# A fused adaLN, masked attention-like product and routed expert kernel: mask loaded first, batch 0's modulation rows spread by one-hot products, four banks for the second transposes

## The chip, the cores and the metric

The kernel runs on one core of one Trainium2 chip. The metric is the device time of one execution in microseconds (us). Most executions agree within 0.3%.

## The reference

`L0_attn_x` (called x) has 4 batches of 256 rows with 512 columns. A modulation vector per batch, `silu(c) @ wmod`, is cut into six rows of 512: sa, ca, ga, sb, cb, gb. What is computed, cut to what matters:

```python
mod = (_silu(L0_c) @ L0_wmod).reshape(4, 6, 1, -1)
sa, ca, ga, sb, cb, gb = (mod[:, 0], mod[:, 1], mod[:, 2], mod[:, 3], mod[:, 4], mod[:, 5])
ga = (2 * (ga >= 0) - 1) * jnp.maximum(jnp.abs(ga), 0.25)     # gb likewise
h = _layernorm(x) * (1 + ca) + sa
attn = jnp.einsum('ds,td->st', w1, w2) * sparse_mask
y = jax.nn.gelu(jnp.einsum('bds,st->bdt', h, attn) + b2, approximate=False)
x = x + ga * y
h = _layernorm(x) * (1 + cb) + sb
# routed experts: logits = h @ gate_w.T, the best 2 of 32, softmax over the two,
# out[t] = sum over the two of weight * (expert_w[e] @ h[t] + expert_b[e])
x = x + gb * out
```

## The kernel before, in words

The 1,024 rows of x lie in eight tiles n = 0 to 7 of 128 rows, two tiles ("a pair") per batch. Products with fp32 accuracy are made of three fp32r products: every operand is split into a high part (a ScalarE cast) and a low part (a VectorE subtraction), and `product` (L1162) issues hi x hi, hi x lo and lo x hi for each of four chunks of the contraction. Five engines run their own streams, written out by hand: the order of the work is the order of the calls in the code of each engine, and semaphores (`wait_ge`, `then_inc`) order the engines against each other. A wait holds all that is behind it on its engine.

Ahead of the expert loop the kernel does this:

1. SP asks for w1 and w2 (two halves each), x of batch 0, the constants, the row b2, then modulation weights ("units" 2 to 6, 1 MB each, `load_unit`), the mask in four pieces (`load_mask`), the other batches of x and the gate, in the order of L344 to L372. Behind them stand the stores and broadcasts of the rows SB and CB, the first experts' weights, and per tile `store_h2` and `reload` (L378 to L401).
2. TensorE makes the product of w1 and w2 in four slices c (`attn_rest`, L1255); VectorE multiplies each by the mask (`mask_attn`), ScalarE casts it (`attn_cast`), VectorE takes the low part (`attn_lo_part`).
3. Each modulation row is a job of TensorE (`mod_row`, L1170) into one of two PSUM banks, read by ScalarE (`read_row`). The 512 values of a batch lie on four partitions of `row_of[n]`. SA and CA are turned into columns (`mod_columns`, `read_col`). GA, SB and CB are needed along all partitions, in the tile `bc`: the row is stored to DRAM (`store_row`, L319) and loaded back with a stride of zero (`broadcast_row`, L323), batch 0 first, then batches 1 to 3. GA is bounded first, by POOL (`bound_ga`, L1037).
4. Per pair b: VectorE takes statistics (`first_stats`), POOL makes the reciprocal root in four small operations (`first_rstd`), ScalarE normalises (`norm_rows`), TensorE transposes (`transposes`), ScalarE modulates and casts (`modulate`, `pair_cast`), VectorE takes the low part (`ht_lo_part`).
5. Per tile n: TensorE makes `attention(n)` (L1201, twelve products and one for the bias b2, L1213), ScalarE the Gelu (`gelu`), VectorE multiplies by GA and adds x (`add_attn`, L714), POOL the mean (`second_mean`), ScalarE the squares (`squares`), POOL the root (`second_rstd`), VectorE scales with CB and SB (`scale_rows`, L734), TensorE transposes into one of two PSUM banks (`transposes2`, L1215), ScalarE copies (`copy_h2t`), TensorE makes 32 logits into the same bank (`logits`), VectorE picks the best two (`pick`, and `pick_hot` per pair).
6. VectorE and TensorE work out the slot of each row (`ranks`, `place_rows`, `hot_rows`, `table`), POOL gathers rows by indirect DMA, and the loop over the 32 experts begins. After it the rows are scattered, weighted, added and stored.

A bank of `transposes2` is free when the pick of the tile two before has read its logits:

```python
if n < 2:
    pe.wait_ge(ht_ready, 3 * NC)
else:
    pe.wait_ge(logits_read, n - 1)
```

## Time and profile before

| what | value |
|---|---|
| three runs | 253.46, 253.83, 253.99 us, median 253.83 |
| the profiled execution | 251.85 us, its span 249.9 us |
| mean granted TensorE clock | 0.864 |
| PE, PEld busy | 188.3 us (75%), 137.2 us (55%) |
| DVE, ACT, POOL busy | 177.8 us (71%), 145.9 us (58%), 129.8 us (52%) |
| moved by DMA | 67.08 MB, mean 268 GB/s |
| start of the loop's first expert product | 111.06 us from the span's start |

PE is TensorE's matmuls, PEld its weight loads, DVE is VectorE, ACT is ScalarE, POOL is GpSimd, SP the engine that only issues DMAs here. Each row of a timeline gives start and length in us from the start of the span, and in brackets how long its engine had been idle and what released it. L1165 is a line of the kernel. Names of tiles are cut at a digit (h2 is h, mod_rows keeps its name). The profile is of one execution; its times are its own, and the median of the runs stands beside them only as a sum.

### The profile page before, as it was taken

How to read it: one execution, taken by the hardware profiler on the slowest of the kernel's cores; microseconds unless marked ns; L12 is line 12 of the kernel's file. 1: busy time of each engine (PE TensorE's matmuls, PEld its weight loads, DVE VectorE, ACT ScalarE, POOL GpSimd, SP SyncE). 2: the span in 40 equal slices, each digit the busy share in tenths (PEclk: the TensorE clock that was granted, in tenths of full speed). 3: DMA queues.
4: the chain of work that ended last, by engine and by line, in shares of the span. 5: the costliest groups of instructions: out<-in, count | busy, mean ns of one | idle time of the engine just before them, and what ended most of it. 6: DMA issues, size and time to landing. Idle time of an engine off the chain costs nothing.

```text
span 249.9 us, 3534 instructions
## 1 busy us (share of the span) xinstructions
PE 188.3 (75%) x1042; PEld 137.2 (55%) x1042; DVE 177.8 (71%) x273; ACT 145.9 (58%) x228; POOL 129.8 (52%) x136
## 2 busy tenths in 40 slices
PE   0599594769996686649999999999999999920000
PEld 0488482557784685437677676776776767600000
DVE  0745904664787657855799899798998997626992
ACT  3535638446544370116899798898997988503400
POOL 0030651522233141588768797888887642753770
PEclk9999998679999655559999999999999999985555
DMA  5999959997687480289899999999997521139932
GB/s 153 362 364 387 386 148 312 367 414 328 245 281 288 142 325 0 62 282 315 306 352 345 383 360 346 371 348 368 374 366 265 201 65 33 36 101 394 344 132 84
DMA packets 20586, 67.08 MB, mean 268 GB/s; under 512 B 3612, under 2 KB 4124, under 8 KB 16348
## 3 DMA queue, kind: packets, MB, share of 16 engines
q1 hardware_dynamic: 15848, 56.22, 62.0%
q0 software_dynamic: 4400, 9.52, 11.8%
q10 hardware_dynamic: 324, 1.18, 1.6%
q8 instruction: 6, 0.10, 0.2%
q14 instruction: 8, 0.07, 0.1%
HBM read 60.34 MB, written 10.75 MB: 284 GB/s over the span
## 4 chain that ended last, share of the span: by engine, by line
PE 55%; DMA 14%; DVE 11%; issue 7%; SPq 5%; ACT 4%; POOL 3%; POOLq 0%; DVEq 0%
PE ps_m L1167 12%; PE ps_m L1165 12%; PE ps_m L1166 12%; DMA raw<-in_wmod 5%; PE ps_t L1347 5%; DMA attn_hi<-h_rows,slot_at 3%; PE ps_y L1364 3%; SPq L354 2%; DVE raw L986 2%; DMA bc<-mod_rows 2%; PE ps_y L1165 2%; PE ps_t L1229 2%; PE ps_y L1166 2%; PE ps_y L1167 2%; DMA raw<-y_rows 1%
## 5 line engine op out<-in xcount | busy, mean ns | idle before, releaser
L684 DVE TENSOR_TENSOR w_lo<-raw,w_hi 128x1024 fp32r<-128x1024 f32 x56 | 70.9, 1285 | 13.5 <-ACT w_hi L454 13.3
L454 ACT CAST w_hi<-raw 128x1024 fp32r<-128x1024 f32 x56 | 57.2, 1052 | 6.7 <-DMA raw<-in_w 2.9
L1165 PE MATMUL ps_m<-w_hi,ht_hi 128*96 128x512 f32 x128 | 52.4, 409 | 0.0
L1167 PE MATMUL ps_m<-w_hi,ht_lo 128*96 128x512 f32 x128 | 50.7, 396 | 0.0
L1166 PE MATMUL ps_m<-w_lo,ht_hi 128*96 128x512 f32 x128 | 50.6, 395 | 0.0
L1167 PEld LDWEIGHTS ps_m<-w_hi,ht_lo 128*96 128x96 f32 x128 | 20.9, 163 | 8.9 <-issue 0.2
L1165 PEld LDWEIGHTS ps_m<-w_hi,ht_hi 128*96 128x96 f32 x128 | 21.0, 164 | 6.9 <-issue 0.3
L1166 PEld LDWEIGHTS ps_m<-w_lo,ht_hi 128*96 128x96 f32 x128 | 21.0, 164 | 6.7 <-issue 0.2
L890 DVE TENSOR_TENSOR ht_lo<-ps_t,ht_hi 128x384 fp32r<-128x384 f32 x32 | 17.7, 552 | 7.1 <-ACT ht_hi L607 4.3
L1078 POOL DMA_INDIRECT attn_hi<-h_rows,slot_at x14 | 17.2, 1228 | 7.5 <-DVE slot_at L866 3.8
L1082 POOL DMA_INDIRECT y_rows<-g,slot_at x14 | 15.7, 1125 | 5.8 <-issue 4.6
L1093 POOL TENSOR_TENSOR xs<-xs,h 128x512 f32<-128x512 f32 x8 | 15.3, 1909 | 5.6 <-DVE h L908 5.5
L607 ACT CAST ht_hi<-ps_t 128x384 fp32r<-128x384 f32 x30 | 14.3, 478 | 5.7 <-PE ps_t L1347 5.7
L1033 POOL TENSOR_SCALAR rstd<-square 128x1 f32<-128x1 f32 x8 | 4.5, 568 | 23.5 <-ACT act L506 23.4
L1155 POOL TENSOR_TENSOR xs<-xs,raw 128x512 f32<-128x512 f32 x7 | 11.9, 1695 | 8.3 <-DVE raw L989 8.3
L718 DVE TENSOR_TENSOR act<-act,bc 128x512 f32<-128x512 f32 x8 | 5.5, 691 | 15.0 <-DMA bc<-mod_rows 9.8
L684 DVE TENSOR_TENSOR w_lo<-bc,w_hi 128x1024 fp32r<-128x1024 f32 x12 | 14.3, 1214 | 1.2 <-ACT w_hi L454 1.2
L502 ACT ACTIVATE act<-ps_y 128x512 f32<-128x512 f32 x8 | 4.8, 595 | 17.8 <-PE ps_y L1213 17.8
L1078 POOL DMA_INDIRECT attn_lo<-h_rows,slot_at x12 | 13.1, 1092 | 3.7 <-issue 3.7
L1082 POOL DMA_INDIRECT y_rows<-y_more,slot_at x9 | 11.1, 1228 | 7.3 <-ACT y_more L612 5.3
L1165 PE MATMUL ps_y<-attn_hi,w_hi 128*128 128x512 f32 x24 | 11.1, 463 | 4.6 <-DVE w_lo L709 4.6
L1021 POOL TENSOR_SCALAR rstd<-mv 128x2 f32<-128x2 f32 x4 | 1.9, 480 | 23.1 <-DVE mv L693 23.0
(167 smaller groups left out, 400.9 us busy)
## 6 DMA issues: line engine op xcount, KB each, us to landing
raw<-in_wexp SPq DMA_DIRECT2D x26, 1024.0 KB, 9.4
raw<-in_wmod SPq DMA_DIRECT2D x6, 1024.0 KB, 12.9
bc<-in_wexp SPq DMA_DIRECT2D x6, 1024.0 KB, 10.1
raw<-y_rows SPq DMA_DIRECT2D x8, 512.0 KB, 7.3
xs<-in_x SPq DMA_DIRECT2D x4, 512.0 KB, 12.6
h_rows<-h SPq DMA_DIRECT2D x8, 256.0 KB, 2.2
out<-xs SPq DMA_DIRECT2D x8, 256.0 KB, 2.4
bc<-mod_rows SPq DMA_DIRECT2D x2, 768.0 KB, 9.0
```

The costliest lines, as they stand in the source:

```text
L454: s.copy(w_hi[:, u % 2, c, :], slot3(slot)[:, c, :]).then_inc(hi_ready, 1)
L607: s.copy(column_part(ht_hi, k), gathered_t(k)).then_inc(xt_hi_done, 1)
L684: d.tensor_tensor(w_lo[:, j % 2, c, :], slot3(slot)[:, c, :], w_hi[:, j % 2, c, :].bitcast(F32), ALU.subtract).then_inc(lo_ready, 1)
L890: d.tensor_tensor(column_part(ht_lo, k), gathered_t(k), column_part(ht_hi, k).bitcast(F32), ALU.subtract).then_inc(xt_lo_done, 1)
L1078: q7.indirect_dma_start(ring_g[s], None, h2_rows, bass.IndirectOffsetOnAxis(ap=at, axis=0), bounds_check=T - 1, oob_is_err=False).then_inc ...
L1082: q7.indirect_dma_start(y_rows, bass.IndirectOffsetOnAxis(ap=at, axis=0), rows, None, bounds_check=K * T - 1, oob_is_err=False).then_inc(d ...
L1093: q7.tensor_tensor(xs[:, n, :], xs[:, n, :], bias_row, ALU.add).then_inc(bias_added, 1)
L1155: q7.tensor_tensor(xs[:, n, :], xs[:, n, :], raw[:, n, 0:D], ALU.add).then_inc(out_ready, 1)
L1165: t_.matmul(out_, l_hi(c), r_hi(c), start=(c == 0), stop=False)
L1166: t_.matmul(out_, l_hi(c), r_lo(c), start=False, stop=False)
L1167: ins = t_.matmul(out_, l_lo(c), r_hi(c), start=False, stop=(c == NC - 1 and not more))
L1347: ins = t_.transpose(gathered_t(u % 2)[:, c, :], ring_g[u % RING][:, c * P:(c + 1) * P], ident[0:S, 0:S])
```

## The change

It does these things:

- SP asks for all four mask pieces ahead of units 2 to 4, and for expert 0's weights ahead of the stores of SB and CB.
- Batch 0 of GA, SB and CB no longer goes through DRAM. A new job of TensorE, `spread`, multiplies a one-hot column of the identity, repeated 128 times, with `row_of[n]`, four products of 128 columns into one bank; ScalarE copies the bank into `bc` (`read_spread`). Only batches 1 to 3 are still broadcast by DMA. There are eleven PSUM jobs instead of eight.
- GA is bounded by VectorE (`bound_gain(GA, 0)`, which GB had already) instead of POOL.
- Batch 0's modulation is shared: ScalarE makes tile 0, VectorE tile 1 (`modulate_second`).
- `attention(0)` starts without the low parts and takes them last; the other tiles start with the bias product. The bias row and its selector fill 128 partitions instead of 64.
- `transposes2` uses four banks from n = 4 on (`row_bank`), and `copy_h2t` four buffers.
- A Gelu of a small tile, overwritten later, stands ahead on ScalarE, so that its table is loaded there.
- The orders of ScalarE, VectorE, POOL and TensorE are laid anew.

```diff
-ROW = {GA: 4, SB: 5, CB: 6, GB: 7}
+ROW = {GA: 4, SB: 6, CB: 7, GB: 10}
+SPREAD = {GA: 5, SB: 8, CB: 9}
...
+        def row_bank(n):
+            return 2 + n % 2 if n < 4 else n % 4
...
+            for c in range(NC):
+                load_mask(c)
             load_unit(2)
             load_unit(3)
-            load_mask(0)
-            load_mask(1)
+            load_unit(4)
             load_x(1)
-            load_mask(2)
-            load_mask(3)
-            load_unit(4)
...
+            sp.wait_ge(lo_ready, 2 * SPLIT)
+            load_expert(0, 0)
             for n in (SB, CB):
                 sp.wait_ge(m_read, ROW[n] + 1)
                 store_row(sp, n)
-            sp.wait_ge(lo_ready, 2 * SPLIT)
-            load_expert(0, 0)
-            for b0, b1 in ((0, 1), (1, NB)):
-                for n in (SB, CB):
-                    sp.wait_ge(mod_stored[n], 16)
-                    broadcast_row(sp, n, b0, b1)
             load_unit(FIRST - 1)
+            for n in (SB, CB):
+                sp.wait_ge(mod_stored[n], 16)
+                broadcast_row(sp, n, 1, NB)
...
+            def read_spread(n):
+                read_m(SPREAD[n], bc[:, n, 0, :], ps_m[:, SPREAD[n] % 2, :])
...
+            def modulate_second():
+                v.wait_ge(t_done, PAIR)
+                v.wait_ge(m_read, COL_CA + 1)
+                rows = pair_rows[0].rearrange("p (t c m) -> p c t m", t=PAIR, c=NC)
+                for c in range(NC):
+                    d.tensor_scalar(rows[:, c, 1:2], pair_ps[0][:, 1:2, c * P:(c + 1) * P], mod_col[:, 1, c, 0:1],
+                                    mod_col[:, 0, c, 0:1], ALU.mult, ALU.add).then_inc(ht_second_ready, 1)
...
             def add_attn(n):
                 v.wait_ge(gelu_done, n + 1)
-                v.wait_ge((mod_landed if n < PAIR else rest_landed)[GA], 16)
+                if n < PAIR:
+                    v.wait_ge(m_read, SPREAD[GA] + 1)
+                else:
+                    v.wait_ge(mod_landed[GA], 16)
...
+            attn_lo_part(3)
+            modulate_second()
             ht_lo_part(0)
-            attn_lo_part(3)
+            bound_gain(GA, 0)
+            first_stats(1)
             first_stats(2)
             add_attn(0)
             first_stats(3)
+            add_attn(1)
             ht_lo_part(1)
-            add_attn(1)
...
             first_rstd(0)
             first_rstd(1)
-            bound_ga()
             p.wait_ge(gains_ready, 1)
             store_row(p, GA)
-            p.wait_ge(mod_stored[GA], 16)
-            broadcast_row(p, GA, 0, 1)
-            broadcast_row(p, GA, 1, NB)
             first_rstd(2)
             second_mean(0)
+            p.wait_ge(mod_stored[GA], 16)
+            broadcast_row(p, GA, 1, NB)
+            second_rstd(0)
             first_rstd(3)
-            second_rstd(0)
...
+            def spread(n):
+                pe.wait_ge(m_read, SPREAD[n] - 1)
+                if n == GA:
+                    pe.wait_ge(gains_ready, 1)
+                for q in range(NC):
+                    ins = t_.matmul(ps_m[:, SPREAD[n] % 2, q * P:(q + 1) * P],
+                                    ident[:, q * QUAD:q * QUAD + 1].broadcast_to([P, P]), row_of[n],
+                                    start=True, stop=True)
+                ins.then_inc(m_done, 1)
...
             def transposes2(n):
                 pe.wait_ge(h2_ready, n + 1)
                 if n < 2:
                     pe.wait_ge(ht_ready, 3 * NC)
+                elif n < 4:
+                    pe.wait_ge(logits_read, n - 1)
+                elif n < 6:
+                    pe.wait_ge(ht_ready, 4 * NC)
                 else:
-                    pe.wait_ge(logits_read, n - 1)
+                    pe.wait_ge(logits_read, n - 3)
...
             mod_row(2, ROW_SA)
-            mod_row(3, ROW_CA)
             transposes(0)
             transposes(1)
+            attn_rest(3)
+            mod_row(3, ROW_CA)
...
             mod_row(4, ROW[GA])
             attention(0)
+            spread(GA)
             mod_row(5, ROW[SB])
+            attention(1)
             mod_row(6, ROW[CB])
             transposes(2)
             transposes(3)
-            attention(1)
+            spread(SB)
+            spread(CB)
             transposes(4)
             transposes(5)
             attention(2)
+            attention(3)
             transposes(6)
             transposes(7)
-            attention(3)
             transposes2(0)
```

Where the engines' orders move, three places matter here. On **POOL**, after `first_rstd(1)`. Before (L1044 is the last operation of `bound_ga`, L321 and L324 the store and the broadcasts of GA, L1021 to L1024 `first_rstd`, L1028 `second_mean`, L1033 and L1034 `second_rstd`):

```order
L321 DMA mod_rows<-bc 4x32x128
L324 DMA bc<-mod_rows 128x512
L324 DMA bc<-mod_rows 128x1536
L1021 TENSOR_SCALAR rstd<-mv 128x2
L1022 TENSOR_TENSOR rstd<-rstd,half 128x2
L1023 TENSOR_TENSOR less_mean<-mv,rstd 128x2
L1024 TENSOR_SCALAR less_mean<-less_mean 128x2
L1028 TENSOR_SCALAR less_mean2<-sum2 128x1
L1021 TENSOR_SCALAR rstd<-mv 128x2
L1022 TENSOR_TENSOR rstd<-rstd,half 128x2
L1023 TENSOR_TENSOR less_mean<-mv,rstd 128x2
L1024 TENSOR_SCALAR less_mean<-less_mean 128x2
```

and now (L327 the store, L332 the broadcast of batches 1 to 3, L1055 to L1058 `first_rstd`, L1062 `second_mean`, L1067 and L1068 `second_rstd`):

```order
L327 DMA mod_rows<-bc 4x32x128
L1055 TENSOR_SCALAR rstd<-mv 128x2
L1056 TENSOR_TENSOR rstd<-rstd,half 128x2
L1057 TENSOR_TENSOR less_mean<-mv,rstd 128x2
L1058 TENSOR_SCALAR less_mean<-less_mean 128x2
L1062 TENSOR_SCALAR less_mean2<-sum2 128x1
L332 DMA bc<-mod_rows 128x1536
L1067 TENSOR_SCALAR rstd2<-square2 128x1
L1068 TENSOR_TENSOR rstd2<-rstd2,half 128x1
L1055 TENSOR_SCALAR rstd<-mv 128x2
L1056 TENSOR_TENSOR rstd<-rstd,half 128x2
L1057 TENSOR_TENSOR less_mean<-mv,rstd 128x2
```

`second_mean(0)` moved ahead of the broadcast, and `second_rstd(0)` ahead of `first_rstd(3)`; `second_mean(1)` stands behind all of them in both.

On **ScalarE**, from Gelu of tile 0. Before (L502 `gelu`, L458 and L465 the reads of SB and CB, L476 `norm_rows`, L485 `modulate`, L493 `pair_cast`, L506 `squares`):

```order
L502 ACTIVATE act<-ps_y 128x512
L458 COPY bc<-ps_m 128x128
L465 ACTIVATE bc<-ps_m 128x128
L476 ACTIVATE norm<-xs,less_mean,rstd 128x512 x2
L485 ACTIVATE y_more<-ps_t,mod_col 128x2x128 x4
L493 CAST w_hi<-y_more 128x1024
L502 ACTIVATE act<-ps_y 128x512
L506 ACTIVATE act,square2<-xs,less_mean2 128x512
L485 ACTIVATE norm<-ps_t,mod_col 128x2x128 x4
L493 CAST w_hi<-norm 128x1024
```

and now (L514 `gelu`, L463 and L470 reads, of 512 columns `read_spread`, L484 `norm_rows`, L495 `modulate`, L505 `pair_cast`, L518 `squares`):

```order
L514 ACTIVATE act<-ps_y 128x512
L463 COPY bc<-ps_m 128x512
L463 COPY bc<-ps_m 128x128
L484 ACTIVATE y_more<-xs,less_mean,rstd 128x512 x2
L518 ACTIVATE act,square2<-xs,less_mean2 128x512
L514 ACTIVATE act<-ps_y 128x512
L470 ACTIVATE bc<-ps_m 128x128
L484 ACTIVATE norm<-xs,less_mean,rstd 128x512 x2
L463 COPY bc<-ps_m 128x512 x2
L518 ACTIVATE act,square2<-xs,less_mean2 128x512
L495 ACTIVATE y_more<-ps_t,mod_col 128x2x128 x4
```

`gelu(1)` and both `squares` moved ahead of `modulate(1)` (the tile y_more), and two `read_spread` came in there.

On **VectorE**, in the tail. Before (L753 and L754 `pick(3)`, L760 to L766 `pick_hot(1)`, L745 and L747 `scale_rows(7)`):

```order
L753 MAX top<-ps_t 128x8
L754 MAX_INDEX top_at<-top,ps_t 128x8
L760 CAST top_e<-top_at 128x2x2
L761 TENSOR_TENSOR hot<-cst,top_e 128x2x64
L764 TENSOR_TENSOR prod<-hot 128x64
L766 TENSOR_TENSOR before<-before,prod 128x32 x2
L745 SCALAR_TENSOR_TENSOR h2<-xs,less_mean2,bc 128x512
L747 SCALAR_TENSOR_TENSOR h2<-h2,rstd2,bc 128x512
```

and now (L784 and L785 `pick`, L776 and L778 `scale_rows(7)`, L791 to L797 `pick_hot(1)`):

```order
L784 MAX top<-ps_t 128x8
L785 MAX_INDEX top_at<-top,ps_t 128x8
L776 SCALAR_TENSOR_TENSOR h2<-xs,less_mean2,bc 128x512
L778 SCALAR_TENSOR_TENSOR h2<-h2,rstd2,bc 128x512
L791 CAST top_e<-top_at 128x2x2
L792 TENSOR_TENSOR hot<-cst,top_e 128x2x64
L795 TENSOR_TENSOR prod<-hot 128x64
L797 TENSOR_TENSOR before<-before,prod 128x32 x2
```

`scale_rows(7)` moved ahead of `pick_hot(1)`.

## Rows read from the trace of the kernel before

**Rows 1.** Windows view, 111 to 218 us: length, busy us (instructions) per engine, PEclk, DMA, GB/s

```profile
111.00:218.00 107.00, 107.00 (x519) 73.29 (x517) 92.25 (x97) 89.46 (x130) 79.30 (x64) 0.99 0.80 286
```

**Rows 2.** Chain of waits in order of time: start us, us, what

```profile
32.08 3.04 DMA mod_rows<-bc
...
72.06 0.23 PE ps_y L1167
72.29 0.43 PE ps_y L1213
```

**Rows 3.** Timeline of DVE: start us, us, line, operation, [idle before <- releaser]

```profile
19.75 1.37 DVE L700 TENSOR_TENSOR h<-ps_t,g 128x512 f32<-128x512 f32 x2 [4.22 <-DMA g<-in_maskt]
...
40.99 0.69 DVE L718 TENSOR_TENSOR act<-act,bc 128x512 f32<-128x512 f32 x1 [9.78 <-DMA bc<-mod_rows]
...
42.33 0.69 DVE L692 BATCH_NORM_STATS2 stats<-xs 128x6 f32<-128x512 f32 x1
...
43.95 1.19 DVE L709 TENSOR_TENSOR w_lo<-y_more,w_hi 128x1024 fp32r<-128x1024 f32 x1
```

**Rows 4.** Timeline of PE, attention(0), attention(2) and what follows

```profile
29.74 0.47 PE L1165 MATMUL ps_y<-attn_hi,ht_hi 128*128 128x512 f32 x1 [1.87 <-DVE attn_lo L704]
...
45.19 0.80 PE L1165 MATMUL ps_y<-attn_hi,w_hi 128*128 128x512 f32 x1 [4.63 <-DVE w_lo L709]
...
52.36 1.97 PE L1198 MATMUL ps_t<-cst,bc 128*128 128x128 f32 x8 [2.09 <-ACT bc L476]
...
58.48 0.47 PE L1165 MATMUL ps_y<-attn_hi,w_hi 128*128 128x512 f32 x1
```

**Rows 5.** Timelines of PE, then DVE, in the tail, 83 to 94 us

```profile
88.89 1.09 PE L1222 MATMUL ps_t<-cst,h 128*128 128x128 f32 x4 [0.69 <-DVE top_at L754]
...
91.33 0.99 PE L1237 MATMUL ps_m<-prod,cst 128*128 128x192 f32 x2
...
83.47 0.75 DVE L745 SCALAR_TENSOR_TENSOR h<-xs,less_mean,bc 128x512 f32<-128x512 f32 x1
...
88.24 0.20 DVE L753 MAX8 top<-ps_t 128x8 f32<-128x32 f32 x1 [2.82 <-PE ps_t L1229]
...
90.02 1.23 DVE L684 TENSOR_TENSOR w_lo<-raw,w_hi 128x1024 fp32r<-128x1024 f32 x1
93.00 0.56 DVE L776 TENSOR_TENSOR norm<-ps_m,hot 128x384 f32<-128x384 f32 x1 [1.76 <-PE ps_m L1238]
```

**Rows 6.** Timeline of PE, an fp32 product of 512 columns in the loop

```profile
121.33 1.12 PE L1364 MATMUL ps_y<-bc 32*128 32x512 f32 x2
```

**Rows 7.** Timeline of ACT, batch 1 and gelu(7)

```profile
39.76 1.90 ACT L485 ACTIVATE y_more<-ps_t,mod_col 128x256 f32<-128x256 f32 x4
...
42.70 0.59 ACT L502 ACTIVATE act<-ps_y 128x512 f32<-128x512 f32 x1
43.19 0.71 ACT L506 ACTIVATE act<-xs,less_mean 128x512 f32<-128x512 f32 x1
...
77.42 0.60 ACT L502 ACTIVATE act<-ps_y 128x512 f32<-128x512 f32 x1 [2.90 <-PE ps_y L1213]
```

**Rows 8.** POOL's first two rstd operations by line (ns min/median/max), then its timeline

```profile
L1021 POOL TENSOR_SCALAR rstd<-mv x4: 219/293/1113, 14.6 to 44.1; 128x2 f32<-128x2 f32 x4
...
L1022 POOL TENSOR_TENSOR rstd<-rstd,half x4: 719/864/1123, 15.0 to 45.3; 128x2 f32<-128x2 f32 x4
...
32.08 0.99 POOL L321 DMA_DIRECT2D mod_rows<-bc  x1 [0.31 <-POOL bc L1044]
...
44.11 1.11 POOL L1021 TENSOR_SCALAR rstd<-mv 128x2 f32<-128x2 f32 x1 [1.39 <-DVE mv L693]
...
51.69 0.72 POOL L1033 TENSOR_SCALAR rstd<-square 128x1 f32<-128x1 f32 x1 [3.67 <-ACT act L506]
52.49 0.58 POOL L1034 TENSOR_TENSOR rstd<-rstd,half 128x1 f32<-128x1 f32 x1
```

**Rows 9.** DMA issues: operation, queue, count, KB each, median us to landing

```profile
bc<-mod_rows POOLq DMA_DIRECT2D x1, 768.0 KB, 9.8
```

More of the change, by code:

```diff
@@ L232, in adaln_moe @@
         mod_landed = [sem(f"mod_landed{n}") for n in range(4)]
-        rest_landed = [sem(f"rest_landed{n}") for n in range(3)]
         attn_done = sem("attn_done")
@@ L510, in copy_h2t @@
                 a.wait_ge(t2_done, n + 1)
[L511 to L513 removed]
+                if n >= NC:
+                    a.wait_ge(logits_done, n - NC + 1)
+                s.copy(g[:, n % NC, :], ps_t[:, row_bank(n), :]).then_inc(h2t_ready, 1)
             def expert_hi(i, u, h):
@@ L533, in attn_cast @@
                 s.copy(attn_hi[:, c, :], h2[:, c % 2, :]).then_inc(attn_hi_done, 1)
+            s.activation(mod_col[:, 0], c_raw[:], ACT.Gelu)
             a.wait_ge(b2_landed, 16)
@@ L545, in _ @@
             modulate(0)
-            attn_cast(2)
             pair_cast(0)
             read_row(ROW[GA], row_of[GA])
-            attn_cast(3)
+            gelu(0)
+            read_spread(GA)
+            read_row(ROW[SB], row_of[SB])
             norm_rows(2)
             norm_rows(3)
-            gelu(0)
-            read_row(ROW[SB], row_of[SB])
+            squares(0)
+            gelu(1)
             read_row_plus_1(ROW[CB], row_of[CB])
@@ L556, in _ @@
             norm_rows(5)
+            read_spread(SB)
+            read_spread(CB)
+            squares(1)
             modulate(1)
             pair_cast(1)
-            gelu(1)
-            squares(0)
             modulate(2)
             pair_cast(2)
-            gelu(2)
-            squares(1)
             norm_rows(6)
             norm_rows(7)
+            gelu(2)
             gelu(3)
             squares(2)
-            copy_h2t(0)
             modulate(3)
             pair_cast(3)
+            squares(3)
+            copy_h2t(0)
             gelu(4)
-            squares(3)
+            squares(4)
             copy_h2t(1)
+            gelu(5)
+            squares(5)
+            copy_h2t(2)
             read_row(ROW[GB], row_of[GB])
-            gelu(5)
-            squares(4)
-            copy_h2t(2)
             gelu(6)
-            squares(5)
+            squares(6)
             copy_h2t(3)
             gelu(7)
-            squares(6)
             copy_h2t(4)
@@ L812, in _ @@
             attn_lo_part(0)
-            first_stats(1)
             mask_attn(2)
@@ L844, in _ @@
             pick(3)
+            scale_rows(7)
             pick_hot(1)
-            scale_rows(7)
             pick(4)
@@ L1160, in _, with product @@
             t_ = nc.tensor
-            def product(out_, l_hi, l_lo, r_hi, r_lo, chunks=range(NC), more=False):
+            def product(out_, l_hi, l_lo, r_hi, r_lo, chunks=range(NC), onto=False):
                 for c in chunks:
-                    t_.matmul(out_, l_hi(c), r_hi(c), start=(c == 0), stop=False)
+                    t_.matmul(out_, l_hi(c), r_hi(c), start=(c == 0 and not onto), stop=False)
                     t_.matmul(out_, l_hi(c), r_lo(c), start=False, stop=False)
-                    ins = t_.matmul(out_, l_lo(c), r_hi(c), start=False, stop=(c == NC - 1 and not more))
+                    ins = t_.matmul(out_, l_lo(c), r_hi(c), start=False, stop=(c == NC - 1))
                 return ins
@@ L1208, in attention @@
                 m = slice((n % 2) * P, (n % 2 + 1) * P)
-                product(ps_y[:, n % 2, :], lambda c: pair_hi[b][:, c, m], lambda c: pair_lo[b][:, c, m],
-                        lambda c: attn_hi[:, c, :], lambda c: attn_lo[:, c, :], more=True)
+                out_ = ps_y[:, n % 2, :]
                 if n == 0:
-                    pe.wait_ge(b2_ready, 2)
-                t_.matmul(ps_y[:, n % 2, :], b2_pick[:], b2_rows[:], start=False, stop=True).then_inc(y_done, 1)
+                    for c in range(NC):
+                        t_.matmul(out_, pair_hi[b][:, c, m], attn_hi[:, c, :], start=(c == 0), stop=False)
+                    pe.wait_ge(attn_lo_done, NC)
+                    for c in range(NC):
+                        t_.matmul(out_, pair_hi[b][:, c, m], attn_lo[:, c, :], start=False, stop=False)
+                    pe.wait_ge(b2_ready, 2)
+                    t_.matmul(out_, b2_pick[:], b2_rows[:], start=False, stop=False)
+                    pe.wait_ge(ht_lo_done, 1)
+                    for c in range(NC):
+                        ins = t_.matmul(out_, pair_lo[b][:, c, m], attn_hi[:, c, :], start=False,
+                                        stop=(c == NC - 1))
+                else:
+                    t_.matmul(out_, b2_pick[:], b2_rows[:], start=True, stop=False)
+                    ins = product(out_, lambda c: pair_hi[b][:, c, m], lambda c: pair_lo[b][:, c, m],
+                                  lambda c: attn_hi[:, c, :], lambda c: attn_lo[:, c, :], onto=True)
+                ins.then_inc(y_done, 1)
             def transposes2(n):
@@ L1296, in _ @@
             logits(1)
+            mod_row(7, ROW[GB])
             attention(6)
```

68 lines of the change are left out of this document (34 added, 34 removed).

## The prediction, made before the changed kernel was run

> **What bounds the kernel now.** I read the windows by stage first: from 111 to 218 us TensorE is busy for 107.00 of 107.00 us [rows 1]. That is the expert loop. The change touches nothing in it, so time can only come from the 111 us ahead of it, and every microsecond by which the loop starts earlier should come off the end. Next I read the chain of waits over those 111 us [rows 2]: the bounded gain row of GA goes out to DRAM (3.04 us) and comes back spread over the partitions, and only then does VectorE make batch 0's first attention row, at 40.99, after 9.78 us idle [rows 3]. Third, the TensorE order [rows 4]: attention(2) starts cold at 45.19 after 4.63 us idle (its first matmul 0.80 us, that of attention(0) 0.47), and attention(3) waits behind the transposes of rows 6 and 7, which begin at 52.36 after 2.09 us. Last, the tail [rows 5]: scale_rows(7) begins at 83.47, but its transposes run only at 88.89, released by a pick (the same PSUM bank), VectorE waits 2.82 us for logits, and place_rows comes at 93.00. From there to the loop nothing changes, so I forecast the moment of place_rows.
>
> **Part by part, on the clock of this trace.**
>
> *Start and batch 0.* The masks go ahead of the modulation loads, so VectorE's 4.22 us wait for a mask at 19.75 [rows 3] goes. What is late next is TensorE: slice 3 of the attention product now stands behind SA's product and two transposes, the CA product behind that, and the column reads behind CA. I estimate pair_cast(0) done at 29.35 and attention(0) started at 29.4; before it started at 29.74 [rows 4]. Its first eight products need no low part, so ht_lo(0), 1.19 us like the next one [rows 3], lies beside them. Rows end at about 32.75. Worth nearly nothing by itself. The Gelu table moves into ScalarE's early wait for the bias row, and ended before beside attention(0): nothing. The bias row is now 128 partitions instead of 64, some 130 KB more in a full load queue, covered by that same wait.
>
> *Gain and spread.* On VectorE the bound is four operations on a quarter of the columns of the 0.69 us ones [rows 3], so between 0.17 and 0.69 each; I take 0.3 for a quarter with its fixed part, 1.25 in all: from 30.6 to 31.85 (at worst 1.5 later, and POOL with it). Then first_stats(1) and (2), 1.62 each [rows 3]: 35.1. The spread row: four fp32 products of 128 columns after attention(0). No such product is in the trace. A 512-column fp32 product takes 1.05 us for its two instructions (1.12 merged) [rows 6], so a quarter of it 0.26 and four 1.05, which I take, as that stretch has a granted clock of 0.99 [rows 1] and attention(0) just ahead of the spread is quick as well. At best a product costs half of a transposed tile's 0.25 in the slow row of eight at 52.36 [rows 4], 0.5 for four; at worst as much as a 192-column one late in the trace, 0.8 each from 91.33 [rows 5], 3.2. With 1.05 they end at 33.8, and a copy like Gelu's 0.59 [rows 7] ends at 34.4. VectorE is not free sooner, so add_attn(0) starts at 35.1 instead of 40.99: **5.9 us earlier**. At 3.2 it would start at 36.6. SB and CB cost two more spreads, done on TensorE at 41.8, and two copies on ScalarE, done at 42.7, beside the waits below; at 3.2 each they would hold ScalarE until 46.7 and cost 3.5 of the gain.
>
> *What is late next: POOL.* All of it now follows stats(1), which VectorE ends at 33.5. A chain first_rstd is 1.6 us at the least and 2.8 at the most, by the extremes of its first two operations (0.22 to 1.11, 0.72 to 1.12) [rows 8]. In POOL's order: first_rstd(1) to 35.2; the store's issue (0.31 and 0.99) to 36.5; first_rstd(2) to 38.2; second_mean(0), 0.25, to 38.45; the wait for the store, in DRAM at 38.5 if it takes 3.04 again [rows 2]; the broadcast's issue, 0.6, to 39.2; second_rstd(0), 1.3 [rows 8], needing squares(0) at 39.35, to 40.7; first_rstd(3), 2.2 (the middle), to 42.9; second_mean(1) to 43.2. ScalarE has squares(1) ahead of modulate(1): 0.70 from 43.25 [rows 7]. Then modulate(1) and pair_cast(1), 2.94 from 39.76 to 42.70 in the row [rows 7], end at 46.9, and ht_lo(1) at 48.1. Before, ht_lo(1) ended at 45.14 [rows 3]. So attention(2) starts **3.0 later** than before, at 48.15.
>
> The 2.2 rests on a collision. In the trace POOL's first operation at 44.11 took 1.11 us where the shortest took 0.22, beside ht_lo(1) at 43.95 on VectorE, and one at 51.69 took 0.72 [rows 3, 8]. The Trainium skill, "SBUF — State Buffer", section "Who interferes with whom", says that a VectorE instruction with two SBUF inputs and a GpSimd instruction that reads SBUF exclude each other for the whole instruction. That speaks against this change, which puts add_attn(1) beside first_rstd(3). By it the chain would take the long 2.8, and the sum would be 0.6 less gain; the rows agree with it where they show both.
>
> *Attention(2) to (4).* TensorE has been idle since about 42.7, longer than before the cold start, so I keep its 5.1 us (45.19 to the Gelu behind it) less the bias step. The bias product, now with 128 rows, costs 0.43 in the chain against 0.23 for the others [rows 2]; I take 0.23 (gain 0.20 a row tile, between 0 and 0.30). Attention(2) ends at 53.05, attention(3) follows at once with 13 x 0.23 = 3.05 and ends at 56.1. Transposes 6 and 7 (1.0) and transposes2(0) (0.5) lead to attention(4) at 57.6 against 58.48 [rows 4]: **0.9 earlier**. So of 5.9 the POOL and ScalarE queues take back 5.
>
> *Rows 4 to 7.* Here the work on TensorE is a fixed sequence, 18.9 us from attention(4) to gelu(7) at 77.42 [rows 4, 7], less 4 x 0.20: gelu(7) at 75.7, **1.7 earlier**. add_attn(7) follows 0.64 later as now; its 1.42, second_mean(7) and squares(7) without the wait behind second_rstd(6), then 1.3 for the root: 80.3. scale_rows(7) now stands ahead of pick_hot(1) and ends at 81.85; before, it ran from 83.47 to 85.0: **3.15 earlier**.
>
> *Tail.* With four banks transposes2(6) and (7) no longer wait for picks 4 and 5. What is late next is VectorE: two picks and two pick_hots, 2 x 1.78 (88.24 to 90.02) [rows 5], to 85.4, then ranks on TensorE, 1.67 from 91.33 to place_rows: 87.1 against 93.00 [rows 5]. **5.9 earlier**, of which 2.75 is the tail.
>
> **Sum.** -5.9 (spread) + 5.0 (POOL, ScalarE queue, cold TensorE) - 0.8 (bias product) - 1.45 (squares(7), order of scale_rows(7)) - 2.75 (banks) = -5.9 us. The profiled execution took 251.85 us, span 249.9, so it would take 245.95; the median of the runs is 253.83, 2.0 above the profiled one, and I take the difference from the median: **247.9 us**. With first_rstd(3) at 2.8 or 1.6 and the bias step at 0 or 0.30 on six row tiles it loses 1.8 or gains 1.2: this case runs from 246.7 to 249.7, and to 251.4 with the spread products at their worst.
>
> **Rivals.**
> 1. *The store holds POOL (slower).* Everything on POOL stands behind mod_stored[GA], and expert 0's 1 MB now lies in the load queues ahead of it. If the store lands not after 3.04 but after 9.8, as the 768 KB broadcast on the same queue did [rows 9], squares(1), modulate(1) and all behind move by 6.8: -5.9 + 6.8 = +0.9, 254.7 us. It decides from 8.9 us. For it: a fuller load queue. Against: it is 64 KB, and 3.04 is what it took before. 7%.
> 2. *Four banks free nothing.* If TensorE's last transposes and logits, with ScalarE's expert casts between the copies, are as late as now, the tail's 2.75 is lost: 250.7 us. For it: the 2.82 us wait for logits [rows 5]. Against: the release named is a pick, not a copy. 13%.
> 3. *The queue takes less back.* If first_rstd(3) is short (0.6) and attention(2) runs as attention(0) did after 1.87 us idle [rows 4] (3.05 instead of 4.9): -8.35, 245.5 us. For it: squares(1) need not wait if POOL is quick. Against: my idle gap is 5 us. 18%.
> 4. *Both ends cancel*, within 0.5 us of no change: 4%.
>
> **The numbers.** Forecast 58%, the rivals 13, 18, 7 and 4. Faster by over 0.2% (0.5 us, about what a measurement of this kernel can tell from no change): 58 + 13 + 18 = 89%. The same 4, slower 7. The range 244.9 to 251.4 takes in the forecast's own range, rival 2 and rival 3 and leaves out the other two and the far ends, about 2 in 10.
>
> **What would show it.** Right: add_attn(0) near 35 with no DMA behind it; squares(1) near 43, waiting for POOL's mean; ht_lo(1) some 3 us later than before; attention(3) directly behind attention(2); scale_rows(7) ahead of pick_hot(1), and VectorE without an idle stretch from there to the ranks; place_rows some 6 us earlier; the loop as long as before. Wrong: POOL waiting for mod_rows beyond 39, attention(4) later than 58.5, logits still waiting for picks, or a loop that is longer by what its start gained (then weights would bound it).

## The result, and the profile after

| what | kernel before | changed kernel |
|---|---|---|
| first comparison, 4 runs each | 253.91 us median (253.46 to 254.25) | 246.56 us median (245.82 to 246.83) |
| ratio, 95% interval | | 0.971 (0.968 to 0.973) |
| repeated in a later group (17 and 6 runs) | 251.73 (249.36 to 256.00) | 247.17 (246.68 to 247.32) |
| ratio, 95% interval | | 0.984 (0.980 to 0.988) |
| the profiled execution, its span | 251.85, 249.9 | 245.82, 243.9 |
| first expert product | 111.06 | 105.19 |

The prediction was 247.9 us. The changed kernel is faster by 1.2 to 3.2% (the two intervals taken together), and by 6.0 us (2.4%) between the two profiled executions, where 5.9 were forecast. The executions of the kernel before spread by 2 to 3% within one group, far more than the 0.3% named at the start, and each ratio goes by the faster executions of both kernels alone.

The loop first, which was to be as long as before [rows 1]. The windows view of the changed kernel, 105 to 212 us:

```profile
105.00:212.00 107.00, 107.00 (x520) 73.43 (x518) 92.26 (x97) 89.44 (x130) 79.27 (x64) 0.99 0.80 286
```

TensorE is again busy for 107.00 of 107.00 us, the loop takes 106.67 us from its first to its last product in both kernels, and it starts 5.87 us earlier. So the whole gain lies ahead of it. TensorE's timeline of the changed kernel (start us, us, line, operation, [idle before <- releaser]; L1249 is attention(0), L1211 a spread, L1260 the bias product, now first in every other tile, L1276 transposes2, L1291 the ranks), to hold against [rows 4 to 6]:

```profile
28.80 1.67 PE L1249 MATMUL ps_y<-attn_hi,ht_hi 128*128 128x512 f32 x4 [2.02 <-ACT ht_hi L505]
...
33.44 1.06 PE L1211 MATMUL ps_m<-bc,cst 128*128 128x128 f32 x8
...
48.10 0.80 PE L1260 MATMUL ps_y<-b_rows,b_pick 128*128 128x512 f32 x1 [4.72 <-DVE w_lo L734]
...
53.51 0.40 PE L1260 MATMUL ps_y<-b_rows,b_pick 128*128 128x512 f32 x1
...
57.73 0.48 PE L1260 MATMUL ps_y<-b_rows,b_pick 128*128 128x512 f32 x1
...
82.38 1.11 PE L1276 MATMUL ps_t<-cst,h 128*128 128x128 f32 x4
...
85.77 0.98 PE L1291 MATMUL ps_m<-prod,cst 128*128 128x192 f32 x2 [0.73 <-DVE before L797]
```

Attention(2) starts 2.91 later than before, attention(3) follows it at once, attention(4) is 0.75 earlier, and the transposes of tile 7 no longer wait for a pick. From attention(2) to attention(4) it took 13.29 us before and takes 9.63 now. Before, attention(3) stood behind the transposes of batch 3 and their 2.09 us of wait for ScalarE [rows 4]. VectorE's timeline (L746 is add_attn, L776 scale_rows, L784 pick, L807 place_rows), against [rows 3, 5]:

```profile
35.22 0.69 DVE L746 TENSOR_TENSOR act<-act,bc 128x512 f32<-128x512 f32 x1 [0.93 <-ACT bc L463]
...
46.82 1.22 DVE L734 TENSOR_TENSOR w_lo<-y_more,w_hi 128x1024 fp32r<-128x1024 f32 x1 [6.04 <-ACT w_hi L505]
...
80.78 0.75 DVE L776 SCALAR_TENSOR_TENSOR h<-xs,less_mean,bc 128x512 f32<-128x512 f32 x1 [0.67 <-POOL rstd L1068]
...
83.90 0.18 DVE L784 MAX8 top<-ps_t 128x8 f32<-128x32 f32 x1
...
87.43 0.56 DVE L807 TENSOR_TENSOR norm<-ps_m,hot 128x384 f32<-128x384 f32 x1 [0.54 <-PE ps_m L1292]
```

add_attn(0) is 5.77 earlier and waits 0.93 us for ScalarE's copy of the spread bank, no longer for a DMA. VectorE was free before that copy was there. scale_rows(7) is 2.69 earlier, place_rows 5.57.

In between, the chain of waits of the changed kernel, in order of time, runs through ScalarE:

```profile
40.72 1.80 PE ps_m L1211 x16
42.54 0.59 ACT bc L463
43.13 0.71 ACT act L518 x2
43.84 1.83 ACT y_more L495 x4
45.74 1.05 ACT w_hi L505
46.82 1.24 DVE w_lo L734
```

The two spreads of SB and CB, the copy of CB's bank, squares(1), modulate(1), pair_cast(1), ht_lo(1): POOL is not in it. Here are ScalarE's and POOL's timelines of the changed kernel, against [rows 7, 8] (L518 is squares; L1055 and L1056 the first two operations of first_rstd, L332 the broadcast, L1062 second_mean):

```profile
42.54 0.59 ACT L463 COPY bc<-ps_m 128x512 f32<-128x512 f32 x1 [0.31 <-PE ps_m L1211]
43.02 0.72 ACT L518 ACTIVATE act<-xs,less_mean 128x512 f32<-128x512 f32 x1
...
76.19 0.60 ACT L514 ACTIVATE act<-ps_y 128x512 f32<-128x512 f32 x1 [0.17 <-PE ps_y L1190]
```

```profile
32.78 0.22 POOL L1055 TENSOR_SCALAR rstd<-mv 128x2 f32<-128x2 f32 x1 [15.79 <-DVE mv L710]
33.08 0.72 POOL L1056 TENSOR_TENSOR rstd<-rstd,half 128x2 f32<-128x2 f32 x1
...
35.44 0.55 POOL L1055 TENSOR_SCALAR rstd<-mv 128x2 f32<-128x2 f32 x1
36.07 1.14 POOL L1056 TENSOR_TENSOR rstd<-rstd,half 128x2 f32<-128x2 f32 x1
...
38.09 0.68 POOL L332 DMA_DIRECT2D bc<-mod_rows  x1
...
39.87 0.28 POOL L1055 TENSOR_SCALAR rstd<-mv 128x2 f32<-128x2 f32 x1
40.23 1.13 POOL L1056 TENSOR_TENSOR rstd<-rstd,half 128x2 f32<-128x2 f32 x1
...
41.90 0.22 POOL L1062 TENSOR_SCALAR less_mean<-sum 128x1 f32<-128x1 f32 x1
```

POOL has the mean of tile 1 at 42.12. ScalarE comes to squares(1) only at 43.02, with no idle time, straight from the copy of CB's bank. POOL issues the broadcast at 38.09 without a wait, so the store did not hold it (rival 1).

### The profile page after: what moved, and what is told of

It is laid out like the page before. It is cut to its first block, busy times and chain, and to the rows that moved or that the text cites. A ratio compares the mean times of both kernels' runs of the same rounds, so it can differ in the third digit from the quotient of the medians.

```text
span 243.9 us, 3589 instructions
## 1 busy us (share of the span) xinstructions
PE 187.8 (77%) x1066; PEld 139.0 (57%) x1066; DVE 180.0 (74%) x281; ACT 147.8 (61%) x232; POOL 125.0 (51%) x130
## 4 chain that ended last, share of the span: by engine, by line
PE 67%; DVE 10%; DMA 8%; ACT 6%; issue 6%; POOL 1%; SPq 0%; POOLq 0%; DVEq 0%; ACTq 0%
PE ps_m L1190 12%; PE ps_m L1188 12%; PE ps_m L1189 12%; PE ps_t L1296 5%; PE ps_t L1404 5%; DMA raw<-in_w2t 3%; PE ps_y L1421 3%; PE ps_y L1188 3%; DMA attn_hi<-h_rows,slot_at 3%; PE ps_y L1190 3%; PE ps_y L1189 3%; DVE raw L1020 2%; PE ps_m L1200 2%; DMA raw<-y_rows 1%; DMA y_rows<-g,slot_at 1%
## 5 line engine op out<-in xcount | busy, mean ns | idle before, releaser
L1055 POOL TENSOR_SCALAR rstd<-mv 128x2 f32<-128x2 f32 x4 | 1.4, 355 | 29.3 <-DVE mv L710 29.1
L1062 POOL TENSOR_SCALAR less_mean<-sum 128x1 f32<-128x1 f32 x8 | 3.9, 488 | 19.3 <-DVE xs L747 19.3
L1296 PE MATMUL ps_t<-w_hi 128*128 128x512 f32 x16 | 6.7, 502 | 9.2 <-ACT w_hi L459 9.2
L682 ACT ACTIVATE raw<-raw,weight 128x512 f32<-128x512 f32 x8 | 5.8, 722 | 12.6 <-DMA raw<-y_rows 12.6
L459 ACT CAST w_hi<-bc 128x1024 fp32r<-128x1024 f32 x12 | 12.6, 1050 | 0.0
```

The source lines that it names most:

```text
L459: s.copy(w_hi[:, u % 2, c, :], slot3(slot)[:, c, :]).then_inc(hi_ready, 1)
L1296: return t_.matmul(ps_t[:, c, :], left[:, 0, q, c * P:(c + 1) * P], right[:, 1, q, :], start=start, stop=stop)
```

## The experiments

Each kernel is the changed one with one edit, except `b1`, which is the kernel before with one. Times are medians, ratios are to the kernel before on the same chip. The runs stand in three groups, each on its own chip, and the unedited changed kernel ran as the yardstick in only one of them, with the runs on GA, on the bias row and the first one called "Both". Differences between medians of about 1 us and less are therefore read from the rows of the trace, not from the times.

**The yardstick.** The changed kernel, unedited.

> The changed kernel itself once more, as the yardstick for the others of this group, since the kernel before spread by 2.6% in the group ahead of this one. Theory: the same 0.971 of the kernel before as in its first comparison (0.968 to 0.973), its runs within 1.5 us of one another apart from single ones in which the second gathered block of rows lands late. Rival (the 2.9% belong to one chip): a ratio above 0.980.

247.17 us, ratio 0.984 (0.980 to 0.988): the rival's side. The changed kernel keeps to 1.5 us over both comparisons (245.82 to 247.32); the kernel before moved, from 253.91 to 251.73. So the 2.9% of the first comparison belong in part to its four runs of the kernel before. Whether the chip or those four executions made the difference, these runs do not separate.

**Who holds batch 1: ScalarE's order.**

```diff
-            read_spread(SB)
-            read_spread(CB)
-            squares(1)
             modulate(1)
             pair_cast(1)
+            read_spread(SB)
+            read_spread(CB)
+            squares(1)
             modulate(2)
```

> The changed kernel with one move on ScalarE: read_spread(SB), read_spread(CB) and squares(1) behind pair_cast(1) instead of ahead of modulate(1). Theory (ScalarE's own queue gives back the spread's gain): modulate(1) starts at 41.5 instead of 43.74, ht_lo(1) ends at 45.7 instead of 48.04, attention(2) starts at 45.7 instead of 48.10, and the 2.4 us reach the loop: 244.2 us instead of 246.6. Rival (batch 1 is late for another reason, as VectorE's or POOL's order, or the gain is eaten by a wait further on, as the transposes2 behind scale_rows(0), which now gets its rows later): attention(2) moves, attention(4) does not, 246.6 us.

243.0 us (242.49 to 244.51), ratio 0.966 (0.962 to 0.971): 3.6 us under the changed kernel's first median, 4.2 under the yardstick. Two rows of the timelines of this run, ScalarE's modulate(1) and TensorE's attention(2):

```profile
40.69 1.92 ACT L495 ACTIVATE y_more<-ps_t,mod_col 128x256 f32<-128x256 f32 x4
```

```profile
45.05 0.80 PE L1260 MATMUL ps_y<-b_rows,b_pick 128*128 128x512 f32 x1 [2.65 <-DVE w_lo L734]
```

Attention(2) starts 3.05 earlier. 2.07 of this is the gap (2.65 instead of 4.72); the other 0.98 was there already ahead of it, because attention(0) ran at the higher clock in this execution (below). Behind the shorter gap attention(2) also takes 4.44 us instead of 5.41, and attention(4) is 4.03 earlier (53.70): the gain is not taken back on the way there. It is the fastest version here.

**Who holds batch 1: POOL's order.**

```diff
             second_rstd(0)
+            second_mean(1)
             first_rstd(3)
-            for n in range(1, NT):
+            second_rstd(1)
+            for n in range(2, NT):
                 second_mean(n)
                 second_rstd(n)
```

> The changed kernel with one move on POOL: second_mean(1) ahead of first_rstd(3). Theory as predicted (POOL holds squares(1), modulate(1) and all behind): the mean is there at 41.0 instead of 42.12, attention(2) starts some 0.9 earlier, 245.7 us. Rival (ScalarE comes to squares(1) only at 43.02 anyway, held by the two copies of the spread rows): squares(1) stays at 43.0, attention(2) at 48.1, 246.6 us.

245.56 us (244.61 to 247.77), ratio 0.977 (0.970 to 0.983). The median lies near the 245.7 of the theory, but these runs scatter by 3 us, and the rows decide. POOL's second_mean(1), then ScalarE's squares(1), in the timelines of this run:

```profile
41.41 0.22 POOL L1062 TENSOR_SCALAR less_mean<-sum 128x1 f32<-128x1 f32 x1
```

```profile
43.23 0.72 ACT L518 ACTIVATE act<-xs,less_mean 128x512 f32<-128x512 f32 x1
```

The mean is there 0.5 earlier and squares(1) is not: again it stands behind the copy of CB's bank, and attention(2) starts at 48.31, behind the same gap of 4.72 us. The predicted holder, POOL, is refuted; the median near 245.7 says nothing for it.

**Two banks again.**

```diff
-            return 2 + n % 2 if n < 4 else n % 4
+            return 2 + n % 2
...
-                elif n < 4:
+                else:
                     pe.wait_ge(logits_read, n - 1)
-                elif n < 6:
-                    pe.wait_ge(ht_ready, 4 * NC)
-                else:
-                    pe.wait_ge(logits_read, n - 3)
```

> The changed kernel with two PSUM banks for the second transposes again (the four buffers of the copy stay). Theory as predicted (the banks are worth 2.75 us in the tail): transposes2(6) and (7) wait for pick(4) and pick(5) again, which now stand behind scale_rows(7) and pick_hot(1) on VectorE, VectorE idles 2 to 3 us for logits, place_rows comes at 90.2 instead of 87.43, 249.3 us. Rival (the banks free little, and the tail's gain came from scale_rows(7) being early): place_rows within 0.5 us of 87.4, 246.6 to 247.1 us.

251.92 us, ratio 1.003 (0.999 to 1.008): 4.8 us over the yardstick of the other group, the whole gain. TensorE's timeline of this run, transposes2(5), (6) and (7), and VectorE's place_rows:

```profile
80.17 0.92 PE L1272 MATMUL ps_t<-cst,h 128*128 128x128 f32 x4 [2.84 <-DVE top_at L785]
...
84.66 1.09 PE L1272 MATMUL ps_t<-cst,h 128*128 128x128 f32 x4 [2.03 <-DVE top_at L785]
...
87.98 1.09 PE L1272 MATMUL ps_t<-cst,h 128*128 128x128 f32 x4 [0.69 <-DVE top_at L785]
```

```profile
92.09 0.56 DVE L807 TENSOR_TENSOR norm<-ps_m,hot 128x384 f32<-128x384 f32 x1 [1.76 <-PE ps_m L1288]
```

Each of the last three tiles waits for the pick of the tile two before. place_rows is 4.66 later than with four banks, and only 0.91 earlier than in the kernel before, though scale_rows(7) was 2.15 earlier here (81.32 against 83.47): without the banks the tail loses more than half of what was gained ahead of it.

**Four banks alone**, the same edit the other way, on the kernel before.

> The kernel before with nothing but the four PSUM banks for the second transposes (and the four buffers of their copies). Theory (what the two-bank run showed: every one of the last three transposes2 waits a whole turn of pick, transposes, copy, logits): place_rows comes 4 to 4.6 us before its 93.00, and the time is 4 to 4.6 us under the kernel before. Rival, as predicted (only VectorE's 2.82 us wait for logits goes): 2.8 us.

248.08 us (245.39 to 250.68), ratio 0.988 (0.977 to 1.000): an interval that holds both expectations. Its profiled execution took 249.32 us, more than the median, so only a distance within the tail is read: from scale_rows(7) at 84.07 to place_rows at 89.80, 5.73 us, where the kernel before takes 9.53 (83.47 to 93.00 [rows 5]). So 3.8 us, between the two.

**GA through DRAM again.**

```diff
-ROW = {GA: 4, SB: 6, CB: 7, GB: 10}
-SPREAD = {GA: 5, SB: 8, CB: 9}
+ROW = {GA: 4, SB: 5, CB: 6, GB: 9}
+SPREAD = {SB: 7, CB: 8}
...
             store_row(p, GA)
-            first_rstd(2)
-            second_mean(0)
             p.wait_ge(mod_stored[GA], 16)
+            broadcast_row(p, GA, 0, 1)
             broadcast_row(p, GA, 1, NB)
+            first_rstd(2)
+            second_mean(0)
```

> The changed kernel with batch 0's row of GA through DRAM again: its spread job is left out, POOL stores the row, waits, and broadcasts batch 0 and then batches 1 to 3 ahead of first_rstd(2), as before the change; SB and CB are still spread. Theory (the spread of GA carries the head's gain): the store is issued at 34.4, add_attn(0) starts 8.9 us behind it as before the change (32.08 to 40.99), at 43.3 instead of 35.22, and since the orders are laid for an early add_attn(0), squares(1), modulate(1) and attention(2) come some 7 us later, 253.5 us instead of 246.6: the whole change is lost. Rival (the round trip is hidden behind ScalarE's and POOL's queue, which take back 5 of the 5.9 us anyway): at most 2 us longer.

252.39 us, ratio 1.004 (1.001 to 1.008): 5.2 us over the yardstick. add_attn(0) in VectorE's timeline of this run, and first_rstd(2) in POOL's:

```profile
43.13 0.69 DVE L746 TENSOR_TENSOR act<-act,bc 128x512 f32<-128x512 f32 x1 [7.49 <-DMA bc<-mod_rows]
```

```profile
40.11 0.22 POOL L1055 TENSOR_SCALAR rstd<-mv 128x2 f32<-128x2 f32 x1
40.41 0.72 POOL L1056 TENSOR_TENSOR rstd<-rstd,half 128x2 f32<-128x2 f32 x1
```

The round trip through DRAM was not hidden. add_attn(0) waits for it, 7.9 later than in the changed kernel (1.3 of this stood there ahead of the store: POOL issued it at 35.73, not 34.39); attention(2) starts at 54.11, 6.0 later.

**The bias row on 64 partitions again.**

```diff
-        b2_rows = sb("b2_rows", [P, D], F32R)
-        b2_pick = sb("b2_pick", [P, P], F32R)
+        b2_rows = sb("b2_rows", [2 * QUAD, D], F32R)
+        b2_pick = sb("b2_pick", [2 * QUAD, P], F32R)
...
```

> The changed kernel with the bias row and its selector on 64 partitions again, as before the change; the order of the products stays (the bias product first). Theory as predicted (0.20 us per row tile): the first step of attention(3) to (7) takes 0.2 longer, gelu(7) starts 0.8 to 1.2 later than in the changed kernel, the time is 0.8 to 1.2 us longer. Rival (the 0.43 us of the bias step in the chain of before was the drain of the last product of the tile and no cost of the 64 rows): no step changes, the same time.

248.53 us against the yardstick's 247.17, 1.4 more. From the start of attention(3) to that of attention(7) it takes 20.29 us (55.09 to 75.38), the changed kernel 19.39 (53.51 to 72.90): 0.23 a tile, where 0.20 was taken. This is net of a wait: ahead of logits(0) TensorE stands 0.43 us for ScalarE here, 0.82 in the changed kernel. Without it the four tiles differ by 1.29 us, 0.32 each.

**pick_hot(1) ahead of scale_rows(7) again.**

```diff
-            scale_rows(7)
             pick_hot(1)
+            scale_rows(7)
```

> The changed kernel with pick_hot(1) ahead of scale_rows(7) again. Theory as predicted (the order of scale_rows(7) is worth 1 us of the 1.45): scale_rows(7) starts at 81.4 instead of 80.78 and the time is 0.7 to 1 us longer. Rival (VectorE has 0.67 us of idle before scale_rows(7) that pick_hot(1) fills, and works through the same list to the ranks): transposes2(7) some 0.6 later, ranks at the same place within 0.2 us, the same time.

246.14 us (244.38 to 246.59). scale_rows(7) starts at 81.87, the ranks at 85.95. From add_attn(7), at 77.25 here and 76.82 in the changed kernel, to the ranks it is 8.70 us against 8.95. So scale_rows(7) is 0.66 later by the same measure and nothing follows from it: pick_hot(1) fills VectorE's idle 0.67.

**The masks late again.**

```diff
-            for c in range(NC):
-                load_mask(c)
             load_unit(2)
             load_unit(3)
-            load_unit(4)
+            load_mask(0)
+            load_mask(1)
             load_x(1)
+            load_mask(2)
+            load_mask(3)
+            load_unit(4)
```

> The changed kernel with the loads in the order of before: units 2 and 3, masks 0 and 1, x of batch 1, masks 2 and 3, unit 4. Theory as predicted (the early masks are worth nearly nothing by themselves, as TensorE and the column reads are late next): attention(0) within 0.5 us of 28.80, the time within 0.5 us. Rival (VectorE's new order puts the second half of the modulation, the gain's bound and the statistics behind the last mask, so a late mask moves all of them): mask_attn(3) at about 26.5 instead of 23.86, add_attn(0) and all behind 1.5 to 2.6 us later.

246.03 us (245.84 to 246.97). VectorE waits 3.85 us for a mask at 19.40, and the last slice is masked at 23.92 against 23.86, behind its own product on TensorE. Attention(0) starts at 28.86 against 28.80. The early masks are worth nothing that shows.

**The gap ahead of attention(2), filled.** The products fill time in which TensorE has nothing to do; nobody reads them.

```diff
             transposes(5)
+            pe.wait_ge(m_read, SPREAD[SB] + 1)
+            for _ in range(18):
+                t_.matmul(ps_m[:, 0, :], b2_pick[:], b2_rows[:], start=True, stop=True)
             attention(2)
```

> The changed kernel with 18 extra products of the bias row with its selector, into the PSUM bank of the modulation rows, whose result nobody reads, in TensorE's 4.72 us gap ahead of attention(2). Theory (attention(2) costs 5.4 us instead of 3.0 because TensorE stood idle before it and runs at the lower clock): the products end at about 47.6, attention(2) starts at 48.1 as before, its thirteen steps take 0.23 each, it ends at 51.1 instead of 53.5, and 244.2 us instead of 246.6. Rival (it is slow for another reason, as its operands, or the gain is lost because attention(3) and the transposes 6 and 7 wait for ScalarE): 246.6 us.

244.73 us (244.05 to 247.09), ratio 0.973 (0.967 to 0.978). TensorE's timeline of this run: the products, attention(2), attention(3), and the second gathered block ahead of the loop:

```profile
43.87 4.34 PE L1343 MATMUL ps_m<-b_rows,b_pick 128*128 128x512 f32 x18
...
48.98 0.51 PE L1260 MATMUL ps_y<-b_rows,b_pick 128*128 128x512 f32 x1 [0.78 <-DVE w_lo L734]
...
52.05 0.40 PE L1260 MATMUL ps_y<-b_rows,b_pick 128*128 128x512 f32 x1
...
105.49 0.90 PE L1407 MATMUL ps_t<-cst,attn_hi 96*128 96x96 f32 x4 [5.70 <-DMA attn_hi<-h_rows,slot_at]
```

Attention(2) takes 3.07 us instead of 5.41: the lower clock after the idle time cost 2.3. The median is 1.8 us under the changed kernel's first and 2.4 under the yardstick. In this execution the loop gained nothing, since a gathered block came late (5.70 us of wait, 3.12 in the changed kernel).

**Both**, the move on ScalarE and 9 such products.

> The kernel with modulate(1) and pair_cast(1) ahead of the reads of SB's and CB's spread rows, and 9 extra products whose result nobody reads in the gap of 2.65 us that is left ahead of attention(2). Theory (queue and lower clock are two costs that add): attention(2) starts 2.4 to 3 us earlier than in the changed kernel and runs its thirteen steps at 0.23, attention(4) starts 4.5 to 5 us earlier than its 57.73, and the time is 4 to 4.5 us under the changed kernel's of the same group. Rival (with both gone ScalarE or VectorE is late next, the squares or the scaled rows): attention(4) gains no more than the 2.4 to 3 of the queue alone.

244.06 us (243.29 to 247.02), no better than the move alone. The order of this edit is the reason: the products wait for the copy of SB's bank, which this order has moved behind pair_cast(1). They start at 44.79, after 1.87 us idle, take 3.60 for nine, and hold attention(2) until 48.18.

**Both, in another bank**: `ps_y[:, 1, :]`, behind `gelu_done`, 8 products.

> The kernel with modulate(1) and pair_cast(1) ahead of the reads of SB's and CB's spread rows once more, with 8 extra products whose result nobody reads in the gap ahead of attention(2), now into the PSUM bank that Gelu of tile 1 has left free, so that they no longer wait for ScalarE. Theory (queue and lower clock add): the products run at 0.23 directly behind transposes(5), attention(2) starts as early as in the run with the move alone (2.65 us behind the transposes) and takes 3.0 to 3.3 us instead of 4.4, attention(4) 1.1 to 1.4 earlier than with the move alone, the time 1 us under that run's. Rival (the clock falls anyway, or what is gained is lost to a late gather at the loop's start): attention(2) at 4.4 us again, or the same time as with the move alone.

243.96 us (242.62 to 244.71), ratio 0.976 (0.968 to 0.984). TensorE's timeline of this run, and its windows view over attention(2) and over attention(5) (length, busy us per engine, granted clock, DMA, GB/s):

```profile
42.89 2.07 PE L1343 MATMUL ps_y<-b_rows,b_pick 128*128 128x512 f32 x8
45.78 0.51 PE L1260 MATMUL ps_y<-b_rows,b_pick 128*128 128x512 f32 x1 [0.82 <-DVE w_lo L734]
...
53.06 0.48 PE L1260 MATMUL ps_y<-b_rows,b_pick 128*128 128x512 f32 x1
...
58.23 1.05 PE L1283 MATMUL ps_t<-gate,g 128*128 128x32 f32 x8 [1.50 <-ACT g L525]
59.12 0.58 PE L1260 MATMUL ps_y<-b_rows,b_pick 128*128 128x512 f32 x1
```

```profile
45.70:48.90 3.20, 3.12 (x14) 2.60 (x15) 1.44 (x3) 3.17 (x7) 1.29 (x2) 1.00 1.04 413
...
59.00:63.80 4.80, 4.80 (x17) 3.76 (x17) 2.81 (x8) 1.28 (x3) 1.44 (x4) 0.64 0.98 337
```

Attention(2) is quick (3.07), and attention(4) starts at 53.06, 4.67 ahead of the changed kernel. Then TensorE waits 1.50 us for ScalarE's copy ahead of logits(0), 0.83 with the move alone, and attention(5) falls to the lower clock: 4.65 us to the next transposes instead of 3.08. What attention(2) had won is lost there. ScalarE is late next.

**Not undone by any run:** the spreads of SB and CB, the shared modulation of batch 0, the order of attention(0)'s products, and attention(3) directly behind attention(2). What each is worth alone is open. For the spreads of SB and CB the rows show the price: 1.80 us of TensorE from 40.72 and two copies on ScalarE ahead of squares(1). Their return is not measured: scale_rows(0), which waited 1.82 us for a DMA in the kernel before, starts at 47.97 now and started at 48.30 then.

## Why the prediction was right, and where a step was wrong

- **Bound.** Right: the loop is as long as before, and what it starts earlier comes off the end.
- **Masks, first row tile.** The masks are worth nothing, as forecast (masks late: 246.03 us). But attention(0) ran at the lower clock: 4.64 us from its start to the spread, where the kernel before took 3.33 for the same tile. Tile 0's row ended at 33.6 instead of the forecast 32.75.
- **Spread.** Right in size: the products took 1.06 for 1.05, and without GA's spread 5.2 us are lost. The order of arrival was wrong. "VectorE is not free sooner" than 35.1, says the prediction, and the copy would be done at 34.4; VectorE had finished its statistics at 34.3, and the copy came at 35.1, late by attention(0). Two misses of 0.7 to 0.8 us cancelled, so that add_attn(0) met its 35.1 (35.22) is luck.
- **What is late next.** This step named the wrong engine. The amount was right (attention(2) at 48.10 for 48.15), but it is not POOL that holds squares(1). POOL's mean was there at 42.12, not at 43.2; ScalarE's two copies, which the prediction had put "beside the waits below" and done at 42.7, kept it until 43.02. POOL's order changes nothing, ScalarE's order shortens the gap by 2.07 us. That the forecast of 43.25 met 43.02 hid the mistake.
- **Attention(2), lower clock.** Right in kind, 0.5 too small: 5.41 instead of 4.9. Filled, it takes 3.07. Attention(3) and the transposes behind it made up for most of it, and attention(4) came at 57.73 for 57.6.
- **Bias product, rows 4 to 7.** From attention(4) to gelu(7) 18.46 us for 18.1: the bias saved 0.32 a tile where 0.20 was taken, but TensorE waited 0.82 us for ScalarE's copy ahead of logits(0) (0.43 with 64 partitions), so part of the saving turned into a wait. So gelu(7) came at 76.19 for 75.7.
- **scale_rows(7).** Its 1.45 against gelu(7) came out as 1.46 (2.69 less 1.23), but the order's part of it is off the path: with pick_hot(1) first the ranks start no later.
- **Banks.** The mechanism was right, and in the sum so was the term: place_rows gained 2.88 us more than scale_rows(7) (5.57 less 2.69), for 2.75. As the price of the banks it is too small: with two banks the last three tiles wait in turn, and the ranks on TensorE stand behind the same transposes. Taking the banks away costs 4.66, giving them to the kernel before frees 3.8 of its tail. Read with the other undone parts (5.2 for GA, 1.4 for the bias), the parts come to 11.3, nearly twice the gain: each carries what the others gained.
- **The rivals.** POOL did not wait for the store; in the run with the mean moved it waited 0.62 us, of the 6.8 that rival 1 asked. The banks freed something. Rival 3's quick attention(2) did not come by itself.
- **Sum.** Term by term, forecast and measured: add_attn(0) 5.9 and 5.77 earlier; given back up to attention(4) 5.0 and 5.02; up to gelu(7) 0.8 and 0.48 gained; up to scale_rows(7) 1.45 and 1.46; up to place_rows 2.75 and 2.88. That makes 5.57 for 5.9. Another 0.30 came behind place_rows, where nothing was forecast: the two gathers ahead of the loop made TensorE wait 0.67 and 3.12 us instead of 0.84 and 3.27. Between the profiled executions it is 6.0; against the medians it was 7.35 in the first comparison and 4.6 in the second. The changed kernel's 246.56 is 1.3 under the forecast, since the profiled execution of before lay 2.0 below its median and that of the changed kernel 0.7; why the kernel before spreads so is open.

The collision on which the 2.2 of first_rstd(3) rested is there. Its first two operations took 0.28 and 1.13 us beside add_attn(1), and those of first_rstd(2) 0.55 and 1.14 beside add_attn(0). Beside VectorE's statistics just before they took 0.22 and 0.72, and the same with VectorE idle when GA came by DMA. The Trainium skill, "SBUF — State Buffer", section "Who interferes with whom", says that a VectorE instruction with two SBUF inputs contends with a GpSimd instruction that reads SBUF, and one with a single SBUF input, outside VectorE's two-port modes, does not. The trace agrees with that. Yet the chain took 2.06 us and not the long 2.8 that the prediction drew from the page, and the whole of it was off the path here.

## What to carry to other kernels

When a wait is removed, walk the queue of every engine between there and the next stage, ScalarE's as well: a forecast of the right moment does not show that the right engine holds it, a run that moves one engine's order does. Two errors can cancel in one moment, so compare what each engine waited for, and not only when it started. Undoing one part of a change whose orders are laid for all of them can measure more than its share. An idle gap on TensorE can cost twice, by itself and by the slower tile behind it (4.72 us of gap and 2.3 more here); close it by moving work, and look at once for the next gap.
